# The layer-0 rounds as one body run 17 times, in a new order, on one core

## The chip, the core and the metric

The kernel runs on one core of a Trainium2 chip. The metric is the device time of one execution in microseconds (us). The core has a matmul engine (TensorE, PE in the rows; its weight loads are PEld), VectorE (DVE), ScalarE (ACT), GpSimd (POOL), and SyncE (SP), which here only issues transfers. Each engine works through its own list of instructions in order; they wait for each other by semaphores.

## The reference, cut to what matters

Eight batches of 256 tokens of width 256, a context of 64 rows per batch. Layer 0 is a cross attention with 16 heads followed by a sparse feed-forward with 48 kept experts, of which each token uses 8; layer 1 is a second cross attention and a feed-forward with 8 experts of which each token uses 2.

```python
x = x + L0_xattn(layernorm(x), ctx, mask0, ...)   # q, k, v with bias; clip; softmax; Wo; layernorm of delta
x = x + L0_ffn(layernorm(x), gate, gate_up, down, old_to_new)
x = x + L1_xattn(layernorm(x), ctx, ctx, mask1, ...)
x = x + L1_ffn(layernorm(x), router, gate_up, down)

def L0_xattn(h, c, mask, ...):
    q, k, v = heads(h @ Wq.T + bq), heads(c @ Wk.T + bk), heads(c @ Wv.T + bv)
    p = softmax(clip(where(mask > 0.5, q @ k.T / 4, -1e4), -50, 50))
    d = clip(rs, 0, 0.3) * ((p @ v) @ Wo.T + bo)
    return (d - mean(d)) / sqrt(var(d) + eps) * gamma + beta

def L0_ffn(x, ...):
    logits = where(old_to_new == -1, -inf, x @ gate.T)
    top_v, top_i = top_k(softmax(logits), 8)      # weights divided by their sum
    # each expert takes its first 96 tokens: gather, silu(g) * u, down, scatter-add
```

## The kernel before

Three stretches follow each other. First the layer-0 rounds: for each batch b, layer norm, queries, scores, exp, clip, product with the values (pv), output projection, the second layer norm, residual (x1), the third layer norm (h), gate logits, top 8, and the slot of each token in its expert's list. Then the sparse experts: 12 groups of 4 experts, whose rows GpSimd gathers and adds back in memory by indirect transfers. Then layer 1. Only the first stretch is changed, and what is loaded and prepared for it.

The rounds are a software pipeline. On each engine `body(b, stages)` lists functions of up to five consecutive batches. Letters name the stage: `a_` (stage 0, batch b) is layer norm and queries, `b_` (stage 1, batch b-1) attention up to `b_gamma`; `b_x1`, `b_h`, `c_T`, `c_l`, `c_top`, `c_sel` (stage 2, batch b-2) residual, h, logits and top 8; `c_weight`, `c_count`, `c_pos`, `c_choice`, `c_high`, `c_low`, `c_value` (stage 3, batch b-3) counts and one-hot tables; `d_slots` (stage 4, batch b-4) the slot matmuls. Bodies 0 to 4 fill up, 5 to 7 are full, 8 to 11 drain. ScalarE, VectorE and SP run some of them as hardware loops (`Fori`).

The order around the change is set by hand, by the order of the calls in each `body`. What waits for what is in each function's `at_least` lines. On PE a full body is: scores 0 and 1, counts, scores 2 and 3, slots and the transpose of the weights, `b_pv`, `c_pos`, `c_T`, `a_T`, `b_denT`, `c_l`, `a_q`, `b_spread`, `a_q`, `b_o`. So scores, exp (ScalarE, `b_exp`), clip (GpSimd, `b_clip`), pv, denominators (`b_den`, `b_denT`, `b_rden`, `b_spread`), `b_att`, the projection `b_o` and its bias-add `b_delta` of one batch all stand in one body. The scores of four head blocks share two PSUM banks (1 and 2), so block 2 waits for the exp of block 0. PSUM has eight banks: 0 queries, 1 and 2 scores and denominators, 3 pv, 4 slots, 5 spread and projection, 6 and 7 routing. `prob`, `attT`, `delta`, `k_blk`, `xbeta` and `h_rows` have one buffer each.

Ahead of the rounds PE computes both halves of the layer-0 keys; the value matmuls (`values(0)` to `values(3)`, two batches each) stand in body 1 between the scores, and PE waits for all four before the first pv. SP loads x of batch 0 and the weights, then x of batches 1 to 7 one after the other, then zeroes the accumulation rows, loads expert weights, and only then starts storing x1 and h_rows.

## Time and profile before

| what | value |
|---|---|
| median of 3 runs | 632.95 us (632.71 to 639.23) |
| the profiled execution's time | 634.56 us |
| its span, first to last instruction | 632.7 us |
| mean granted TensorE clock | 0.866 of 2.4 GHz |
| PE busy | 516.4 us (82%), 3362 instructions |
| DVE busy | 398.0 us (63%) |
| ACT busy | 235.8 us (37%) |
| POOL busy | 319.7 us (51%) |

Times in rows are us from the first instruction. Busy shares are means over stretches with different limits; what a change in the rounds is worth has to be read in the rounds. Each fp32 matmul shows as two records.

### The profile page before, as it was taken

Reading aid. Unit: us, or ns where it says so; the run is one execution under the profiler, and the core shown is the slowest. Engines: PE = TensorE matmul, PEld = TensorE weight load, DVE = VectorE, ACT = ScalarE, POOL = GpSimd, SP = SyncE. Lnnn points to the kernel's source line nnn. Section 1 sums busy time; section 2 is a strip of 40 time slices with the busy share of each in tenths; the row PEclk is TensorE's granted clock in tenths of the full one; section 3 lists DMA queues with packets and bytes.
Section 4 is the critical chain, followed back from the end, with each engine's and each line's share of the span. In section 5 each row is a group of like instructions: output and inputs, shape, how many; then the busy total and the mean of one; then the engine's idle time right before and its main releaser. Section 6 shows DMA issues by size and latency. Waiting matters only on the chain.

```text
span 632.7 us, 10742 instructions
## 1 busy us (share of the span) xinstructions
PE 516.4 (82%) x3362; PEld 405.1 (64%) x3362; DVE 398.0 (63%) x1187; ACT 235.8 (37%) x493; POOL 319.7 (51%) x387
## 2 busy tenths in 40 slices
PE   4867899999767767667565289999999999999984
PEld 2645676667454756656454034688888888898984
DVE  4456687888864322122124959888888887887663
ACT  1224343444210221111111024566666657574441
POOL 5354255544212577777777548544444443443321
PEclk9988787788855786776677599999999999999999
DMA  6379211100113495667644443000000000000000
GB/s 195 84 221 316 101 38 34 32 26 20 38 37 99 135 233 144 142 171 180 154 71 53 67 124 108 1 2 18 2 18 1 18 2 18 0 18 19 0 18 18
DMA packets 34583, 47.07 MB, mean 74 GB/s; under 512 B 6830, under 2 KB 28342, under 8 KB 34534
## 3 DMA queue, kind: packets, MB, share of 16 engines
q1 hardware_dynamic: 24998, 35.50, 17.7%
q0 software_dynamic: 7680, 10.33, 9.8%
q10 hardware_dynamic: 1856, 0.63, 0.4%
q8 instruction: 26, 0.43, 0.3%
q14 instruction: 23, 0.19, 0.1%
HBM read 32.51 MB, written 13.92 MB: 73 GB/s over the span
## 4 chain that ended last, share of the span: by engine, by line
PE 51%; DMA 16%; POOL 9%; issue 9%; DVE 7%; SPq 5%; ACT 2%; POOLq 0%; DVEq 0%; ACTq 0%
PE bank L95 7%; PE bank L97 6%; PE bank L96 6%; PE bank L1236 5%; DMA x_all<-in_x 4%; DMA sum_scratch<-x_all,give 3%; DMA sum_scratch<-y_b,give 3%; DMA sum_scratch<-y_a,give 3%; PE bank L1166 2%; POOL prob L467 2%; PE bank L1217 2%; PE bank L1251 2%; PE bank L1269 2%; POOL sum_scratch L554 2%; PE bank L1238 2%
## 5 line engine op out<-in xcount | busy, mean ns | idle before, releaser
L613 POOL TENSOR_TENSOR act_low<-act,act_high 128x256 fp32r<-128x256 f32 x64 | 47.1, 737 | 103.1 <-ACT act_high L863 99.0
L95 PE MATMUL bank<-hT,gu_all_cut 128*128 128x256 f32 x256 | 75.0, 293 | 0.4 <-DVE act L1857 0.4
L96 PE MATMUL bank<-hT_low,gu_all_cut 128*128 128x256 f32 x256 | 71.8, 281 | 0.0
L1869 DVE SCALAR_TENSOR_TENSOR delta<-bank,share_c,delta 128x256 f32<-128x256 f32 x112 | 49.0, 479 | 33.9 <-PE bank L97 33.6
L467 POOL TENSOR_SCALAR prob<-prob,hi,lo 128x512 f32<-128x512 f32 x32 | 28.4, 892 | 64.4 <-ACT prob L679 64.4
L97 PE MATMUL bank<-hT,late_cut 128*128 128x256 f32 x192 | 53.7, 280 | 0.0
L95 PEld LDWEIGHTS bank<-hT,gu_all_cut 128*128 128x128 f32 x256 | 48.2, 188 | 1.9 <-issue 1.1
L96 PEld LDWEIGHTS bank<-hT_low,gu_all_cut 128*128 128x128 f32 x256 | 48.2, 188 | 0.2
L1166 PE MATMUL bank<-xbT,late 128*96 128x96 f32 x256 | 39.5, 347 | 7.9 <-DVE xbT L1693 7.2
L1166 PEld LDWEIGHTS bank<-xbT,late 128*96 128x96 f32 x256 | 37.8, 257 | 9.9 <-DVE xbT L1693 4.7
L603 POOL TENSOR_TENSOR prob<-prob,rden 128x512 f32<-128x512 f32 x32 | 33.9, 1064 | 18.4 <-DVE rden L1779 18.4
L95 PE MATMUL bank<-down_all_cut,act_high 128*128 128x256 f32 x128 | 38.7, 302 | 5.0 <-DVE delta L1869 4.6
L858 ACT ACTIVATE silu<-bank 128x256 f32<-128x256 f32 x64 | 23.8, 381 | 50.7 <-PE bank L97 50.6
L1714 DVE TENSOR_TENSOR act<-silu,bank 96x192 f32<-96x192 f32 x24 | 8.4, 350 | 51.7 <-ACT silu L787 51.7
L97 PEld LDWEIGHTS bank<-hT,late_cut 128*128 128x128 f32 x192 | 36.3, 189 | 0.0
L97 PE MATMUL bank<-down_all_cut,act_low 128*128 128x256 f32 x128 | 36.0, 281 | 0.0
L1236 PE MATMUL bank<-k_blk,qT 128*128 128x512 f32 x64 | 34.0, 613 | 1.4 <-ACT qT L827 1.4
L863 ACT ACTIVATE act_high<-act 128x256 fp32r<-128x256 f32 x64 | 26.4, 412 | 22.2 <-DVE act L1857 22.0
L1693 DVE COPY xbT<-bank 128x384 f32<-128x384 f32 x12 | 6.7, 558 | 44.2 <-PE bank L1153 44.1
L1857 DVE TENSOR_TENSOR act<-silu,bank 128x256 f32<-128x256 f32 x64 | 25.9, 406 | 9.1 <-ACT silu L858 8.4
L1062 PE MATMUL bank<-xb_a,y_b 128*96 128x96 bf16 x128 | 26.3, 364 | 6.4 <-DVE xb_a L1569 6.4
L95 PEld LDWEIGHTS bank<-down_all_cut,act_high 128*128 128x128 f32 x128 | 24.0, 188 | 9.7 <-POOL act_low L613 6.1
(242 smaller groups left out, 1428.0 us busy)
## 6 DMA issues: line engine op xcount, KB each, us to landing
late<-in_gu SPq DMA_DIRECT2D x8, 768.0 KB, 5.2
late<-in_down SPq DMA_DIRECT2D x8, 384.0 KB, 4.8
x_all<-in_gu SPq DMA_DIRECT2D x4, 768.0 KB, 5.1
sum_scratch<-zrow SPq DMA_DIRECT2D x18, 128.0 KB, 2.2
x_all<-in_x SPq DMA_DIRECT2D x8, 256.0 KB, 2.7
gu_all<-in_gu SPq DMA_DIRECT2D x8, 256.0 KB, 8.7
sum_scratch<-x_all SPq DMA_DIRECT2D x8, 256.0 KB, 2.4
rows_scratch<-h_rows SPq DMA_DIRECT2D x8, 256.0 KB, 2.2
```

The source lines that it names most:

```text
L95: pe.matmul(out, left[0].bitcast(F32R), right[0].bitcast(F32R), start=start, stop=False)
L96: pe.matmul(out, left[0].bitcast(F32R), right[1].bitcast(F32R), start=False, stop=False)
L97: return pe.matmul(out, left[1].bitcast(F32R), right[0].bitcast(F32R), start=False, stop=stop)
L467: pool.tensor_scalar(v, v, hi[:, b:b + 1], lo[:, 0:1], ALU.min, ALU.max).then_inc(S["clip_set"], 1)
L603: pool.tensor_tensor(v, v, rden1[:, u, :, None].broadcast_to([P, 8, CTX]), ALU.mult)\
L613: pool.tensor_tensor(act1_low[e % 2][:].bitcast(F32R), act1[e % 2][:], act1_high[e % 2][:], ALU.subtract)\
L863: act.activation(act1_high[e % 2][:].bitcast(F32R), act1[e % 2][:], ACT.Copy).then_inc(S["act1h_set"], 1)
L1062: mm = pe.matmul(banks[4][0:CAP, 0:2 * NEW], hot_low[:, j, :, k], hot_value[:, j, :, :, k], start=first, stop=True, skip_group_check=True)
L1166: mm = pe.matmul(banks[2 + e // 2][0:INTER0, o:o + CAP], gu0[h][:, k, e, INTER0 * s:INTER0 * s + INTER0], xbT[:, k, CAP * e:CAP * e + CAP] ...
L1236: pe.matmul(o, qT[:, m, P * j:P * j + P], k1_blk[:, m].rearrange("p h c -> p (h c)"), start=True, stop=False)
L1857: dve.tensor_tensor(act1[e % 2][:], silu1[e % 2][:], banks[5 + e % 2][:, SEQ:2 * SEQ], ALU.mult)\
L1869: ins = dve.scalar_tensor_tensor(o_rows[:, j, :], banks[7][:, D * j:D * j + D], share_c[:, j, e:e + 1], before, ALU.mult, ALU.add)
```

## The change

- Each engine has one `body(n)`, run for n = 0 to 16 (`BATCH + DEPTH0`) and written out in full; a stage's batch is n minus its own offset. PE has scores at n-3, pv at n-4, transposes of h and all routing at n-6, slots at n-8; VectorE has statistics at n, hs at n-1, attention at n-4, x1 and logits at n-5, routing at n-6, the one-hot tables at n-7.
- The order of the calls in the bodies of PE, VectorE, ScalarE and GpSimd is new; `a_stat`, `b_delta`, `b_x1` and `c_top` are cut in two or three calls so that others stand between statistics and aggregation.
- The scores use four banks, one per head block (`SCORE0_BANK`), shared in time with other uses: 2 with the denominators, 0 with the projection, 5 with pv, 3 with queries, transposed denominators and counts. Bank 1 holds transposes and spread, 7 and 6 routing. The waits follow.
- The second half of the keys and the value matmuls stand in rounds 2 and 3, the constant tables of VectorE in round 3. PE runs 16 matmuls on ones at the start, before the first weights.
- SP issues x of batch 1 and five small loads that ScalarE issued before; x1 and h_rows of batch 0 are stored before the zeroing, of batch 1 before the expert weights, of batch 2 between the two halves of the layer-1 expert weights.

```diff
+DEPTH0 = 9
+SCORE0_BANK = (2, 0, 5, 3)
+VALUE0_BANK = (3, 0, 5, 6)
```
SP, after the loads of x:
```diff
             sp.dma_start(rows_d[TOKENS:PADROWS, :], zrow[:]).then_inc(S["zero_out"], 16)
             for k in range(2):
                 sp.dma_start(sums_d[k][TOKENS:PADROWS, :], zrow[:, 0:D]).then_inc(S["zero_out"], 16)
@@ -347,17 +369,7 @@
                 sp.dma_start(sums_d[1][P * k:P * k + P, :], zrow[:, 0:D]).then_inc(S["zero_out"], 16)
...
             load_w0(0, 1)
-            for e in range(E1):
+            for e in range(E1 // 2):
                 load_w1(e)
-            store_x1(0)
-            with sp.Fori(0, BATCH - 1) as i:
-                store_x1(i + 1)
-                store_w(i)
+            store_w(0)
+            store_x1(2)
+            for e in range(E1 // 2, E1):
+                load_w1(e)
+            store_w(1)
+            for b in range(3, BATCH):
+                store_x1(b)
+                store_w(b - 1)
             store_w(BATCH - 1)
```
GpSimd, the body:
```diff
-            def body(b, stages=range(5)):
-                if 1 in stages:
-                    b_clip(b - 1, 0)
-                    b_clip(b - 1, 1)
-                if 2 in stages:
-                    b_rstd(b - 2)
-                if 1 in stages:
-                    b_clip(b - 1, 2)
-                    b_clip(b - 1, 3)
-                if 2 in stages:
-                    b_rstd2(b - 2)
...
+            def body(n):
+                if 0 <= n - 4 < BATCH:
+                    b_clip(n - 4, 3)
...
+                if 0 <= n - 3 < BATCH:
+                    a_keys(n - 3)
+                if 0 <= n - 5 < BATCH:
+                    b_rstd(n - 5)
+                if 0 <= n - 1 < BATCH:
+                    a_rstd(n - 1)
...
+                if n == 2:
+                    pool.memset(v_blk[0], 0.0).then_inc(S["vblk_zero"], 1)
+                if n == 3:
+                    pool.wait_ge(S["bound_set"], 1)
+                if n == 4:
+                    pool.wait_ge(S["rs_set"], 3)
+                if 0 <= n - 4 < BATCH:
+                    b_beta(n - 4)
+                if 0 <= n - 5 < BATCH:
+                    b_rstd2(n - 5)
+                if 0 <= n - 3 < BATCH:
+                    b_clip(n - 3, 0)
+                    b_clip(n - 3, 1)
+                    b_clip(n - 3, 2)
```
ScalarE, the new body and the loop:
```diff
+            def body(n):
+                if 0 <= n - 4 < BATCH:
+                    b_spread(n - 4)
+                    b_num(n - 4)
+                if 0 <= n - 3 < BATCH:
+                    b_exp(n - 3, 0)
+                    b_exp(n - 3, 1)
+                if 0 <= n - 6 < BATCH:
+                    c_wT(n - 6)
+                if 0 <= n - 3 < BATCH:
+                    b_exp(n - 3, 2)
+                    b_exp(n - 3, 3)
+                if 0 <= n - 5 < BATCH:
+                    c_hT(n - 5)
+                if 0 <= n - 2 < BATCH:
+                    a_q(n - 2)
...
+                if 0 <= n - 3 < BATCH:
+                    b_den(n - 3)
+                if 0 <= n - 6 < BATCH:
+                    c_w(n - 6)
+                if 0 <= n - 5 < BATCH:
+                    c_exp(n - 5)
+                if 0 <= n - 1 < BATCH:
+                    a_hsT(n - 1)
```
PE, start, waits of the scores, and the new body (as it then stands, the old one left out):
```diff
+            pe.wait_ge(S["place_set"], 1)
+            keep_busy(pe, banks[6][:, :], ones_b, 16)
             pe.wait_ge(S["ctx_in"], 16)
-            pe.wait_ge(S["kv_w_in"], 32)
-            for m in range(KC):
+            pe.wait_ge(S["kv_w_in"], 16)
+
+            def keys(m):
...
             def b_s(b, j):
 
-                at_least(pe, S["exp_set"], 4 * b + j - 1)
                 if j == 0:
                     at_least(pe, S["q_set"], 2 * b + 2)
                     at_least(pe, S["k_set"], 2 * b + 2)
+                    at_least(pe, S["den0_set"], b)
+                elif b == 0:
+                    if j < 3:
+                        pe.wait_ge(S["v_set"], 2 * j + 2)
+                elif j == 1:
+                    at_least(pe, S["exp_set"], 4 * b - 2)
+                    at_least(pe, S["delta_set"], b - 1)
+                elif j == 2:
+                    at_least(pe, S["num_set"], b)
+                else:
+                    at_least(pe, S["rden0_set"], b)
+                    at_least(pe, S["countT_set"], b - 2)
                 for m in range(KC):
```
```diff
+            def body(n):
+                if 0 <= n - 6 < BATCH:
+                    c_T(n - 6)
+                if 0 <= n - 3 < BATCH:
+                    a_q(n - 3, 0)
+                if 0 <= n - 6 < BATCH:
+                    c_l(n - 6)
+                if 0 <= n - 3 < BATCH:
+                    a_q(n - 3, 1)
+                if n == 3:
                     values(2)
+                if 0 <= n - 4 < BATCH:
+                    b_pv(n - 4)
+                if 0 <= n - 8 < BATCH:
+                    d_slots(n - 8, 0)
+                if 0 <= n - 2 < BATCH:
+                    a_T(n - 2)
+                if n == 2:
                     pe.wait_ge(S["cdup_set"], 2)
                     pe.wait_ge(S["q_w_in"], 48)
                     values(0)
+                    values(1)
+                    keys(1)
+                    pe.wait_ge(S["wq_in"], 16)
+                if 0 <= n - 4 < BATCH:
+                    b_denT(n - 4)
+                if 0 <= n - 3 < BATCH:
+                    b_s(n - 3, 0)
+                    b_s(n - 3, 1)
+                if 0 <= n - 8 < BATCH:
+                    d_slots(n - 8, 1)
+                if n == 6:
                     pe.wait_ge(S["place_set"], 5)
                     pe.wait_ge(S["map_set"], 5)
+                if 0 <= n - 6 < BATCH:
+                    c_count(n - 6)
+                if 0 <= n - 4 < BATCH:
+                    b_spread(n - 4)
+                if 0 <= n - 6 < BATCH:
+                    c_wT(n - 6)
+                if 0 <= n - 3 < BATCH:
+                    b_s(n - 3, 2)
+                    b_s(n - 3, 3)
+                if n == 3:
+                    values(3)
+                if 0 <= n - 6 < BATCH:
+                    c_pos(n - 6)
+                if 0 <= n - 4 < BATCH:
+                    b_o(n - 4)
+
+            keys(0)
+            pe.wait_ge(S["cst_in"], 16)
+            for n in range(BATCH + DEPTH0):
```
VectorE's new body is of the same kind:
```diff
+            def body(n):
+                if 0 <= n - 6 < BATCH:
+                    c_sel(n - 6)
+                if 0 <= n - 5 < BATCH:
+                    b_x1(n - 5)
+                if 0 <= n - 4 < BATCH:
+                    b_rden(n - 4)
+                if 0 <= n - 7 < BATCH:
+                    c_high(n - 7)
...
+                    b_aggr_h(n - 5)
+                if 0 <= n - 6 < BATCH:
+                    c_count(n - 6)
+                if 0 <= n - 7 < BATCH:
+                    c_low(n - 7)
+                if 0 <= n - 4 < BATCH:
+                    b_att(n - 4)
+                if 0 <= n - 1 < BATCH:
+                    a_norm(n - 1)
+                if 0 <= n - 5 < BATCH:
+                    b_h(n - 5)
+                if n < BATCH:
+                    a_stat(n)
+                if n == 2:
```

The order on three engines shows what the lists of calls become. On PE, in a full round of the kernel before, from the transposes of h to the next scores (L1015 transposes h, L942 hs, L988 the denominators; L997 is spread, L1005 the projection, L961 scores):

```order
L1015 MATMUL bank<-cst,h_rows 128x128 x4
L942 MATMUL bank<-cst,hs 128x128 x4
L988 MATMUL bank<-cst,den 128x128 x2
L1022 MATMUL bank<-gate,hT 128x128 x4
L948 MATMUL bank<-hsT,wq 128x256 x2
L997 MATMUL bank<-cst,spread 128x128 x4
L948 MATMUL bank<-hsT,wq 128x256 x2
L1005 MATMUL bank<-wo,attT 128x256 x4
L961 MATMUL bank<-qT,k_blk 128x256 x4
```

In the changed kernel, a full round from the transposes of hs on (L959 hs, L1019 denominators, L992 scores, L1103 slots, L1070 to L1073 counts, L1029 spread, L1080 weights):

```order
L959 MATMUL bank<-cst,hs 128x128 x4
L1019 MATMUL bank<-cst,den 128x128 x2
L992 MATMUL bank<-qT,k_blk 128x256 x4
L1103 MATMUL bank<-xb_a,y_b 96x96 x8
L1070 MATMUL bank<-ones_b,selsum 128x128
L1073 MATMUL bank<-tri,sel 128x128
L1070 MATMUL bank<-ones_b,selsum 128x128
L1072 MATMUL bank<-ones_b,sel 128x128
L1073 MATMUL bank<-tri,sel 128x128
L1029 MATMUL bank<-cst,spread 128x128 x4
L1080 MATMUL bank<-cst,wsel 128x128 x2
L992 MATMUL bank<-qT,k_blk 128x256 x4
```

Between the transposed denominators and spread now stand two score blocks, half the slots and the counts, where one logits group and half the queries stood; the projection follows after more of the scores.

On VectorE, from the bias-add of the projection on, before:

```order
L1430 TENSOR_TENSOR delta<-bank,bo 128x512
L1434 BN_STATS stat_d<-delta 128x6 x2
L1438 BN_AGGR mv_d<-stat_d 128x2 x2
L1443 SCALAR_TENSOR_TENSOR dgam<-delta,mv_d,gamma 128x256 x2
L1501 TENSOR_TENSOR wsel<-expl,sel 128x128 x2
L1504 RECIPROCAL rdn<-den 128x2
L1451 SCALAR_TENSOR_TENSOR x_all<-dgam,rstd_d,xbeta 128x256 x2
L1455 BN_STATS stat_h<-x_all 128x6 x2
L1459 BN_AGGR mv_h<-stat_h 128x2 x2
```

and after, from the same bias-add (L1469):

```order
L1469 TENSOR_TENSOR delta<-bank,bo 128x512
L1583 MAX key<-key 128x8 x2
L1585 TENSOR_SCALAR part<-key 128x16
L1588 TENSOR_SCALAR high<-part 128x16
L1590 CAST high_b<-high 128x16
L1591 SCALAR_TENSOR_TENSOR low_b<-high,key 128x16
L1475 BN_STATS stat_d<-delta 128x6 x2
L1519 TENSOR_TENSOR logit<-bank,unkept 128x256
L1481 BN_AGGR mv_d<-stat_d 128x2 x2
L1525 MAX top<-logit 128x8 x2
L1528 TENSOR_SCALAR ntop<-top 128x2
L1486 SCALAR_TENSOR_TENSOR dgam<-delta,mv_d,gamma 128x256 x2
```

The choice of the routing batch now stands between bias-add and statistics, logits between statistics and aggregation, top 8 before gamma; the weights and x1 come a good deal later.

On GpSimd, one round before (L467 clip, L479 to L484 the rstd of delta, L461 keys, L473 xbeta):

```order
L467 TENSOR_SCALAR prob<-prob,hi,lo 128x512 x2
L479 TENSOR_SCALAR ve_d<-mv_d,rs 128x2
L482 TENSOR_TENSOR ve_d<-ve_d,half 128x2
L484 TENSOR_SCALAR rstd_d<-ve_d,rs 128x2
L467 TENSOR_SCALAR prob<-prob,hi,lo 128x512 x2
L448 TENSOR_SCALAR ve_h<-mv_h 128x2
L450 TENSOR_TENSOR rstd_h<-ve_h,half 128x2
L448 TENSOR_SCALAR ve_a<-mv_a 128x2
L450 TENSOR_TENSOR rstd_a<-ve_a,half 128x2
L461 TENSOR_TENSOR k_blk<-early,cst 128x2x64 x2
L473 TENSOR_TENSOR xbeta<-x_all,beta 128x256 x2
```

and one after (L481 clip, L475 keys, L493 to L498 the rstd of delta, L487 xbeta):

```order
L481 TENSOR_SCALAR prob<-prob,hi,lo 128x512 x4
L475 TENSOR_TENSOR k_blk<-early,cst 128x2x64 x2
L493 TENSOR_SCALAR ve_d<-mv_d,rs 128x2
L496 TENSOR_TENSOR ve_d<-ve_d,half 128x2
L498 TENSOR_SCALAR rstd_d<-ve_d,rs 128x2
L462 TENSOR_SCALAR ve_a<-mv_a 128x2
L464 TENSOR_TENSOR rstd_a<-ve_a,half 128x2
L487 TENSOR_TENSOR xbeta<-x_all,beta 128x256 x2
L462 TENSOR_SCALAR ve_h<-mv_h 128x2
L464 TENSOR_TENSOR rstd_h<-ve_h,half 128x2
```

The four clips in a row are blocks 0 to 2 at the end of a round and block 3 at the head of the next, ahead of the keys and the rstd of delta, which before stood between clips 1 and 2.

## Rows read from the trace of the kernel before

**Rows 1.** Chain of waits around the last slot matmuls: start, us, what.

```profile
195.56 3.13 PE bank L1062 x16
198.70 5.84 PE bank L1138 x8
```

**Rows 2.** Busy time in one full round: PE, PEld, DVE, ACT, POOL, PEclk, DMA, GB/s.

```profile
134.98:153.87 18.89, 18.09 (x116) 13.09 (x116) 15.68 (x54) 7.51 (x21) 9.11 (x15) 0.82 0.10 31
```

**Rows 3.** The same view, two stretches of that round by TensorE clock.

```profile
134.00:138.70 4.70, 4.33 (x28) 3.63 (x27) 3.57 (x12) 2.17 (x4) 3.53 (x6) 0.98 0.00 0
138.70:145.20 6.50, 6.27 (x48) 3.86 (x48) 5.00 (x17) 1.26 (x3) 4.79 (x9) 0.50 0.25 83
```

**Rows 4.** Timeline of PE near the start: values, first pv, second pv.

```profile
16.93 1.89 PE L932 MATMUL bank<-early,cdup 128*128 128x256 f32 x8
...
28.88 0.64 PE L974 MATMUL bank<-prob,early 128*32 128x256 f32 x8 [1.11 <-DVE early L1580]
...
30.20 0.61 PE L981 MATMUL bank<-prob,cst 128*32 128x256 f32 x8
...
44.78 1.08 PE L974 MATMUL bank<-prob,early 128*32 128x256 f32 x8 [3.74 <-POOL prob L467]
```

**Rows 5.** Waits, 60 to 80 us: VectorE for the store of h_rows.

```profile
DVE h_rows L1466 <- DMA rows_scratch<-h_rows: 4.5, 1, 4.5
```

**Rows 6.** Timeline of PE: pv of a full round, and the last pv.

```profile
140.09 1.08 PE L974 MATMUL bank<-prob,early 128*32 128x256 f32 x8 [0.23 <-POOL prob L467]
...
142.65 1.08 PE L981 MATMUL bank<-prob,cst 128*32 128x256 f32 x8
...
158.99 1.08 PE L974 MATMUL bank<-prob,early 128*32 128x256 f32 x8
```

**Rows 7.** Timeline of VectorE from one bias-add to the next.

```profile
134.00 0.68 DVE L1430 TENSOR_TENSOR delta<-bank,bo 128x512 f32<-128x512 f32 x1
...
137.11 0.48 DVE L1501 TENSOR_TENSOR wsel<-expl,sel 128x128 f32<-128x128 f32 x2
...
138.46 1.11 DVE L1451 SCALAR_TENSOR_TENSOR x_all<-dgam,rstd_d,xbeta 128x256 f32 x2 [0.80 <-POOL rstd_d L484]
...
140.90 0.41 DVE L1511 TENSOR_SCALAR countT<-bank 128x256 bf16<-128x256 f32 x1
...
141.23 0.75 DVE L1400 BATCH_NORM_STATS2 stat<-x_all 128x6 f32 x2
...
142.49 0.73 DVE L1466 TENSOR_SCALAR h_rows<-x_all,mv_h,rstd_h 128x256 f32 x2
...
143.82 0.89 DVE L1410 TENSOR_SCALAR hs<-x_all,mv_a,rstd_a 128x256 f32 x2 [0.60 <-POOL rstd_a L450]
...
144.89 0.26 DVE L1517 TENSOR_SCALAR off<-bank 128x96 f32<-128x96 f32 x1 [0.18 <-PE bank L1052]
...
147.49 0.35 DVE L1418 RECIPROCAL rden<-bank 128x32 f32<-128x32 f32 x1
147.76 0.49 DVE L1549 TENSOR_TENSOR xb_a<-k_blk,high_b 128x768 bf16<-128x768 bf16 x1
...
148.17 0.41 DVE L1473 TENSOR_TENSOR logit<-bank,unkept 128x256 f32<-128x256 f32 x1
...
149.34 0.69 DVE L1425 TENSOR_TENSOR attT<-attT,bank 128x512 f32<-128x512 f32 x1
149.94 0.08 DVE L1486 MATCH_VALUE_LOAD left<-top,logit 128x8 f32 x1
...
151.19 0.95 DVE L1557 TENSOR_TENSOR y_b<-k_blk,low_b 128x1536 bf16<-128x1536 bf16 x1
...
152.97 0.68 DVE L1430 TENSOR_TENSOR delta<-bank,bo 128x512 f32<-128x512 f32 x1
```

**Rows 8.** Waits in a full round: VectorE for its own statistics (three such rows).

```profile
DVE mv_d L1438 <- DVE stat_d L1434: 0.3, 1, 0.3
```

**Rows 9.** Transfers of the first 70 us: last of the first eight loads.

```profile
gate<-in_gate SPq DMA_DIRECT2D x1, 128.0 KB, 9.6
```

420 lines of the change are left out of this document (178 added, 242 removed), and 2 rows, old and new, of the table S.

## The prediction

> **What bounds the kernel now.** I read four views. The chain of waits, taken from the back, shows three stretches: layer-0 rounds until the last slot matmuls at 195.56, a sparse-expert stretch whose chain runs through key and expert matmuls and scatters, and layer 1. [rows 1] shows the seam: slot matmuls at 195.56, the layer-1 keys right behind them at 198.70. The diff leaves everything behind the seam as it is. So the one quantity to forecast is the start of the last slot matmuls; what it moves by, the end moves by.
>
> Next the busy time of one full round, 134.98 to 153.87 [rows 2]: 18.89 us, in which TensorE (PE) is busy 18.09 and VectorE (DVE) 15.68, ScalarE and GpSimd under half. Full rounds are nearly bound by PE. The same round cut by clock [rows 3]: 4.7 us at 0.98, then 6.5 us at 0.50 (the 1.2 GHz level), with PE busy 6.27 of these 6.5. Part of PE's work is therefore work at half clock.
>
> Then the start: the first product of probabilities and values (pv, L974) is at 28.88, the second at 44.78 after a wait of 3.74 us for GpSimd's clip [rows 4]. That second round has no routing work at all and still takes 16 us. The reader is to see that a light round costs nearly what a full one does: scores, exp, clip, pv, denominators, spread, output projection and the bias-add all of one batch stand in one round, so its latency, not its work, sets the time. Last, one wait of 4.5 us of DVE for a store of h_rows that stands behind weight loads [rows 5].
>
> **The new rounds, part by part.** Here n is the round and b a batch; pv(b) stands in round b+4.
>
> *PE's work in a full round.* Nothing is added or removed, so I start from 18.09. The pv group took 3.64 us at half clock (140.09 to 142.65+1.08) [rows 6] and 1.93 at full clock (28.88 to 30.20+0.61) [rows 4]: 1.7 less if the clock holds. So PE needs between 16.4 and 18.1. It no longer waits inside a round for exp (four score banks) or for spread and attT (other work stands between).
>
> *DVE's work.* From one bias-add (134.00) to the next (152.97) are 18.97 us [rows 7]. Of these 0.80 and 0.60 are waits for GpSimd, in the rows' brackets, and three of 0.3 for its own bn_stats [rows 8] go, because something now stands between statistics and aggregation (stat_d, stat_h, stat). That leaves 16.7. From the starts in [rows 7]: delta to gamma 3.1, rden 0.3, attT 0.6, x1 and its statistics 2.4, h 0.7, logit and top 1.2, sel 1.25, weight 0.55, count 0.33, position and choice 2.6, hot_high 0.4, hot_low and values 1.8, the next batch's statistics and hs 2.0.
>
> *Full rounds (n=8 to 10).* PE between 16.4 and 18.1, DVE 16.7, and what they wait for each other. DVE's rden needs the pv of its round and its count the matmuls after that; with DVE about 1 us behind PE both are there. I take the middle of PE's bounds, 17.25, and 0.35 for waits: 17.6, bounds 16.7 (no waits, full clock) and 18.9 (as long as now). The last of the three has no new queries: 17.2.
>
> *Light rounds.* n=4 and n=5 have on PE: query projection 2.0, pv 1.9, transposes and scores 4, spread 0.6, projection 2.0: 10.4. DVE needs about 6 and 10, less. n=6 adds transposes of h, logits, counts and positions: PE 13.7; DVE 14.6 (the list above without hot_high, hot_low, values): 14.4. n=7 has all of DVE: 16.7. The clip that made PE wait 3.74 us [rows 4] is covered: between the last scores of a batch and its pv stand positions, output projection and two query projections, at least 4 us against exp 0.6 and a clip of about 0.9. Here the bound from below is this sum, from above 2 us more for each of three rounds, if the clock falls in them (what pv and its neighbours lose in [rows 6]).
>
> *Start.* The value matmuls (some 2 us a group, 1.89 busy in [rows 4]) move ahead: values(0), values(1) and the second half of the keys stand before the first query projection, which also waits for values(0) to be read. PE can start them only when the last of the first eight loads has landed, near 14 us (9.6 us after an issue at 4) [rows 9]. 14 + 2 + 2 + 2.3 (keys) = 20; query projection 22.3; values(2) 24.3; transposes and four scores 27.2; values(3) 29.2. Round 4 begins at 29.2 and pv(0) at 31.2 where it was 28.88: 2.3 later, bounds 0 and 5. The tables on DVE (2 to 3 us) lie beside the value matmuls.
>
> *Sum to the last pv.* 29.2 + 10.4 + 10.4 + 14.4 + 16.7 + 17.6 + 17.6 + 17.2 = 133.5, plus transposes and logits 1.8: pv(7) at 135.3. Now it is at 158.99 [rows 6]. So 23.7 earlier. The 4.5 us store wait is inside this: in the new order of SP the h_rows store of one batch is ahead of the weight loads, and the next b_h is a round later.
>
> *Drain.* From pv(7) to the last slot matmuls now 36.6 us (158.99 to 195.56), a chain with hardly any other work. In the new order five drain rounds interleave stages of batches 4 to 7, DVE in the front. Working along DVE from 133.5: bias-add, choice, statistics, logits, gamma of round 10 to 138.6; round 11 about 14.8 to 153.4 (all but next-batch statistics, plus 0.8 of wait for a pv at half clock); round 12 to the end of choice(6) 9.7: 163.1; logit(7) waits for PE's transposes and logits at half clock: 165; round 13, sel to choice(7), 7.6: 172.6; hot_high, hot_low, values 2.3: 175. So 39.6 against 36.6: 3 lost. Bounds: 0 and 7 (a further 4 for waits between engines at half clock).
>
> *GpSimd and ScalarE.* Both stay under half busy; the new order puts keys and the clip of block 3 at the round's head. The rstd_d chain (about 1.5 us on GpSimd) gets top, gamma and sel, 3 us, as cover on DVE. Cost nothing; if GpSimd were held by a late clip, x1 would wait up to 0.8 as now.
>
> *SP and loads.* The zero stores and weight loads go 10 to 20 us later than now; they are needed after 195 and have landed by about 100. Nothing. Three hardware loops become written-out rounds; the rows show no wait at a loop's edge, so nothing.
>
> *Net.* 23.7 - 3 = 20.7 earlier. I take 1.2 back for waits the order creates that I haven't found: 19.5. The profiled execution took 634.56 with a span of 632.7; the difference carries over, and 634.56 lies 1.6 above the median 632.95. The forecast is against the median: 632.95 - 19.5 = 613.5.
>
> **The clock, weighed.** In [rows 3] the clock falls to 0.50 at 138.7 after 4.7 us in which PE was busy 4.33 of the time: no pause went before it, but the slot matmuls of 96 columns did. The Trainium skill, page "TensorE: Matmul & The Clock Gate", section "HAM oscillation — how this bites in real kernels", puts the half clock down to idle gaps between groups of matmuls. By that rule the new order, which removes the gaps, keeps the full clock. By the row it falls in each round with slot matmuls.
>
> **Rivals.**
> A, *the clock stays up* (mechanism: the slot matmuls now stand in two pieces with others between, so they don't bring the clock down). Rounds 8 to 10 then take 16.7: 0.9 + 0.9 + 0.5 = 2.3 less, and pv and logits in the drain 1.7 + 0.9 less, with the 1.2 unspent: 6.1 in all, 607.4. For it: no pause left. Against: in [rows 3] it fell in a stretch without a pause. This is also what the skill's rule would do.
>
> B, *latency still sets the round*. Waits on single buffers (prob, attT, delta, k_blk have one copy each) keep light rounds at 13 and full ones at 18.5: 2.6 + 2.6 + 1.7 + 0.9 + 0.9 + 1.3 = 10 back: 623.5. For it: 16 us between the first two pv. Against: the stages are in different rounds.
>
> C, *slower*. One mechanism: prob is one buffer, exp of a batch waits for pv of the one before, and GpSimd's clip 3 is the first instruction of its next round, ahead of keys and rstd. If PE waits there each time, a round can't be shorter than scores to pv to scores. The seven rounds from 29.2 to 133.5 average 14.9; the gain is gone at 17.7, and at today's 19 they end at 162, 29 later: 632.95 + 9 = 642. Decides from a mean of 17.7. Against: 4 us of cover at a price of 1.5.
>
> D, *it doesn't do what it says* or the end is held by something else: a load or store moved later holds the experts: no change, 633.
>
> **How the numbers follow.** Forecast 0.66, A 0.14, B 0.12, C 0.04, D 0.04. Range: the forecast's own bounds (full rounds -2 to +4, light rounds +6, start -2 to +3, drain -3 to +4) won't all fall together; with A and B taken in, 606 to 624. A measurement of this kernel tells about 1% from no change. Faster by over 1% (under 626.6): the forecast, A, B: 0.91. Within 1%: 0.05. Slower: 0.04.
>
> **What would show it.** Right: pv(0) near 31, pv(1) near 42, pv(7) near 135, slot matmuls near 175; rounds 4 and 5 about 10.4 long; no wait of PE for prob over 1 us; DVE busy over 90% of rounds 7 to 10; no DVE wait for the h_rows store. Wrong: PE waiting for attT or k_blk each round, DVE waiting for rstd_d or rden over 1 us, drain over 44 us, or a first gather that isn't right behind the slots.

## The result, and the profile after

The changed kernel took 596.63 us (median of 4 runs, 595.78 to 602.20) against 634.57 for the kernel before on the same chip: a ratio of 0.9412 (95% interval 0.9371 to 0.9453), 38 us faster. Measured again twice, each time beside the kernel before, it took 601.02 against 632.98 (ratio 0.9455, 0.9416 to 0.9493) and 596.32 against 632.65 (0.9431, 0.9400 to 0.9461); the 16 runs of the three lie between 594.95 and 606.03 with a median of 597.2. Ratios and intervals leave out the runs that took over 1.5% more than the fastest of their kernel, here the one of 606.03. Forecast were 613.5, 606 to 624.

The profiled execution took 595.78, its span 593.9, mean clock 0.895. The chain of waits around the last slot matmuls, which answers to [rows 1] (start, us, what):

```profile
158.88 3.13 PE bank L1103 x16
162.01 5.09 PE bank L1175 x8
```

They start 36.7 us earlier than in [rows 1]; behind them the kernel is 2.1 us shorter (435.0 against 437.1), with the same program. That difference says nothing: with the same program this stretch took 434.9 to 438.7 us in the profiles of the experiments. So the change acts ahead of the seam, as forecast; its size is what was missed. Timeline of TensorE: pv(0), which answers to 28.88 in [rows 4], and pv(7), which answers to 158.99 in [rows 6]:

```profile
31.19 0.64 PE L1004 MATMUL bank<-prob,early 128*32 128x256 f32 x8
...
119.70 0.64 PE L1004 MATMUL bank<-prob,early 128*32 128x256 f32 x8
```

From the first pv to the last are 88.5 us, where they were 130.1: 41.6 gained. The start loses 2.3, the drain from pv(7) to the last slots loses 2.6 (39.2 against 36.6). The rounds from one output projection's end to the next, n = 4 to 10, in the view that [rows 2] is from (stretch, length, busy PE, PEld, DVE, ACT, POOL, clock, DMA share, GB/s):

```profile
29.37:38.66 9.29, 9.25 (x75) 6.33 (x74) 5.57 (x22) 5.00 (x10) 6.79 (x12) 1.00 0.39 105
38.66:47.95 9.29, 9.25 (x75) 6.28 (x74) 7.43 (x21) 4.99 (x10) 8.31 (x15) 1.00 0.16 56
47.95:60.05 12.10, 11.85 (x101) 8.64 (x100) 11.19 (x40) 6.78 (x18) 9.37 (x17) 1.00 0.80 262
60.05:73.13 13.08, 12.34 (x100) 8.57 (x99) 12.88 (x47) 7.16 (x20) 9.31 (x15) 1.00 1.01 313
73.13:88.56 15.43, 14.97 (x117) 11.66 (x116) 15.15 (x54) 7.50 (x20) 10.01 (x16) 1.00 0.53 161
88.56:103.25 14.69, 14.69 (x117) 11.77 (x116) 14.41 (x50) 7.49 (x20) 9.21 (x14) 1.00 0.13 41
103.25:117.33 14.08, 14.08 (x113) 11.17 (x112) 13.80 (x49) 6.90 (x19) 8.95 (x14) 1.00 0.13 42
```

The reader is to see three things. All seven stretches are at clock 1.00. In the last ones TensorE and VectorE are both busy nearly throughout. In n = 8 and 9 TensorE has the work that kept it busy for 18.09 us of 18.89 in [rows 2] (117 records against 116); VectorE has 54 instructions in n = 8, as there, but only 50 and 49 in n = 9 and 10, where no next batch needs statistics and hs. And the light rounds, 15.9 us and more before, are close to the sum of TensorE's work (9.25 busy of 9.29).

The longest waits from 73 to 117 us (who waits for whom: total, times, longest) are waits of engines with little to do; no wait of TensorE for prob and none of VectorE is in the list, where the kernel before had those of [rows 4] and [rows 6] (TensorE) and of [rows 7] and [rows 8] (VectorE):

```profile
POOL ve_d L493 <- DVE mv_d L1481: 9.0, 3, 3.7
ACT qT L700 <- PE bank L968: 6.3, 3, 2.1
ACT hT L681 <- PE bank L1051: 6.2, 3, 2.2
POOL xbeta L487 <- DVE x_all L1494: 4.8, 3, 1.9
```

### The profile page after: what moved, and what is told of

Its sections match the earlier page's. It is cut to its first block, busy times and chain, and to the rows that moved or that the text cites. A ratio compares the mean times of both kernels' runs of the same rounds, so it can differ in the third digit from the quotient of the medians.

```text
span 593.9 us, 10633 instructions
## 1 busy us (share of the span) xinstructions
PE 499.5 (84%) x3378; PEld 397.0 (67%) x3378; DVE 391.5 (66%) x1187; ACT 234.5 (39%) x494; POOL 323.3 (54%) x387
## 4 chain that ended last, share of the span: by engine, by line
PE 53%; DVE 14%; DMA 14%; issue 10%; POOL 6%; ACT 2%; SPq 1%; POOLq 0%; DVEq 0%; ACTq 0%
PE bank L98 8%; PE bank L100 7%; PE bank L99 7%; PE bank L1273 5%; DMA sum_scratch<-x_all,give 5%; DMA sum_scratch<-y_a,give 4%; POOL sum_scratch L568 2%; PE bank L1254 2%; PE bank L1288 2%; PE bank L1306 2%; DMA gate<-in_gate 2%; PE bank L1275 2%; PE bank L1203 2%; PE bank L948 2%; PE bank L1103 2%
## 5 line engine op out<-in xcount | busy, mean ns | idle before, releaser
L1203 PE MATMUL bank<-xbT,late 128*96 128x96 f32 x256 | 35.8, 324 | 7.5 <-DVE xbT L1757 6.8
L1203 PEld LDWEIGHTS bank<-xbT,late 128*96 128x96 f32 x256 | 34.2, 235 | 9.4 <-issue 4.4
L481 POOL TENSOR_SCALAR prob<-prob,hi,lo 128x512 f32<-128x512 f32 x32 | 27.0, 852 | 3.9 <-ACT prob L687 3.8
L554 POOL DMA_INDIRECT xb_a<-rows_scratch,take x16 | 15.5, 966 | 24.1 <-DVE take L1739 19.5
```

Of the source, the lines that this page charges most:

```text
L481: pool.tensor_scalar(v, v, hi[:, b:b + 1], lo[:, 0:1], ALU.min, ALU.max).then_inc(S["clip_set"], 1)
L1203: mm = pe.matmul(banks[2 + e // 2][0:INTER0, o:o + CAP], gu0[h][:, k, e, INTER0 * s:INTER0 * s + INTER0], xbT[:, k, CAP * e:CAP * e + CAP] ...
```

## The experiments

Times are medians of all runs, with the ratio to the kernel before measured beside them and its 95% interval; that kernel took 632.7 to 634.6. Labels beginning with b edit the kernel before, with a the changed one. Where the unedited changed kernel was not measured beside an edited one, differences are against its 597.2; as its own median moved between 596.3 and 601.0, such a difference below 5 us says little.

### What bounded the rounds before

**b_queries_twice** and **a_queries_twice** put the same work into both:

```diff
-                for k in range(KC):
+                for k in (*range(KC), *range(KC)):
                     mm = pe.matmul(banks[...][:, SEQ * m:SEQ * m + SEQ], wq0[:, k, ...], hsT[:, k, :],
```

> The kernel before with the same edit: 1.75 us of TensorE work more in each of eight rounds, in a stretch without a wait between transposes and output projection. Theory 'rounds before are a chain through TensorE, so any work on it shows' (my reading of 18.09 busy in 18.89): +12 to +14, 646 to 648. Rival 'the chain passes the queries by on other engines (spread waits for ScalarE, VectorE)': +4 to +9. Rival 'clock': the added work keeps the clock up longer and pays for part of itself: under +9 with a clock that falls less.

> The changed kernel with the query matmuls of layer 0 done twice (the same result): 1.75 us of TensorE work more in each of rounds 3 to 10, at full clock. Theory 'TensorE is the bound of every round': all of it shows, 7 to 8 rounds by 1.75: +12 to +14, 609 to 611. Theory 'VectorE is the bound of the full rounds': rounds 7 to 10 have 0 to 0.9 us of slack each, so +7 to +10: 604 to 607. Theory 'latency': under +4.

Measured: 644.03 (ratio 1.0187, 1.0140 to 1.0235), 10.5 more than before; 609.91 (0.9654, 0.9595 to 0.9712), 12.7 more than the changed kernel. Before, six of the seven rounds from pv to pv grew, by 1.2 to 2.0 us, 1.6 in the mean; the one with the store wait of [rows 5] became shorter by 2.7 (21.92 to 19.26), as it reached the store later and no longer waited. After, the light rounds grew by 1.6 to 1.7 (9.29 to 11.02), the full ones by 0.8 (15.40 to 16.20) and 1.5 (14.66 to 16.13). The queries are on the path in both. The 10.5 of the kernel before lie between the two sums that were expected, because of that one round.

**b_few_slots** and **a_few_slots** take TensorE work away at another place; the sums of seven of eight choices are left out, so the experts get other rows, as many as before:

```diff
-                for k in range(TOPK):
+                for k in range(1):
                     first = isinstance(b, int) and (b, j, k) == (0, 0, 0)
```

> The kernel before with the same edit. Full rounds 4 to 7 lose 2.7 us of TensorE work each, and the last slots 2.7. Theory 'narrow matmuls bring the clock down there': the clock stays at 1.00 in these rounds, 2.7 more, and if work is the bound they fall from 18.4 to 13.5. Theory 'latency is the floor' (the two light rounds took 16.4 and 16.0 at full clock with fillers): they fall to 16, so 10 in four rounds and 2.7 at the end: 620 to 624. Rival 'waits bring it down': it falls in these rounds as in the light ones, behind a longer wait for the clip; rounds of 17 to 18: 625 to 630.

> The changed kernel with one slot matmul in eight (the first of the eight choices; the sums of the other seven are left out, so the experts get other rows, as many as before). TensorE loses 2.7 us in rounds 8 to 12 and at the very end; VectorE keeps all its work. Theory 'VectorE stands right behind TensorE in the full rounds' (13.80 busy in a round of 14.08): rounds 8 to 10 fall by 0.3 to 1.0 each, the end by 2.7: 591 to 593. Rival 'TensorE alone is the bound': 2.7 in each of rounds 8 to 10 and at the end: 584 to 587.

Measured: 627.81 (0.9929, 0.9898 to 0.9959), so 4.9 less, of which 2.5 are the shorter last slots. Of what was expected, the price of the third case is the nearest, and neither of the others holds: the four full rounds did not get shorter (74.22 us together against 74.34). The round ahead of them, with the wait for the store, did (21.92 to 19.37). Two of its full rounds, pv to pv:

```profile
100.14:118.43 18.29, 15.00 (x101) 9.80 (x102) 15.26 (x55) 7.62 (x20) 9.16 (x15) 0.87 0.11 33
118.43:137.38 18.95, 16.16 (x101) 10.86 (x101) 15.74 (x55) 7.51 (x20) 9.11 (x15) 0.77 0.10 31
```

The same two of the kernel before:

```profile
102.86:121.79 18.93, 18.16 (x116) 13.04 (x116) 15.68 (x55) 7.61 (x20) 9.11 (x15) 0.77 0.10 31
121.79:140.09 18.30, 17.04 (x116) 12.26 (x116) 15.27 (x55) 7.62 (x20) 9.17 (x15) 0.87 0.10 32
```

37.24 us against 37.23, with 4.0 us less work of TensorE. The work has turned into a wait, here in its timeline:

```profile
81.42 1.08 PE L974 MATMUL bank<-prob,early 128*32 128x256 f32 x8 [1.81 <-POOL prob L467]
```

This is the finding that my reading lacked. The slots stand between scores and pv, where TensorE would else wait for exp and clip; the queries stand between pv and the next scores, where nothing else runs. I read a round before as a loop: the latency from scores to pv, plus the work from pv to the next scores. That TensorE is busy 18.09 of 18.89 us comes in part from work that lies beside that latency; such a busy share is no bound.

**a_few_slots** gave 596.11 (0.9452, 0.9391 to 0.9513), 1.1 below 597.2: nothing gained that can be told from none, and neither expectation (584 to 587, 591 to 593) holds. Its rounds 8 and 9:

```profile
76.47:94.52 18.05, 15.49 (x103) 11.03 (x102) 17.11 (x63) 7.50 (x20) 10.22 (x16) 0.81 0.31 103
94.52:107.33 12.81, 12.62 (x103) 9.29 (x102) 12.53 (x42) 7.16 (x20) 8.70 (x13) 1.00 0.14 45
```

In the first the clock fell, in the second it didn't, and 12.81 us is what is left then, where the unedited one has 14.66. So the work is on the path when the clock holds: 1.85 of 2.7 us show, with VectorE busy 12.53 of 12.81. The fall in the other round took more than that back.

### Distance between the steps of a batch

**a_scores_late** puts scores and exp of a batch back into the round of its pv. ScalarE's order is changed to match, the wait of block 1 is for the delta one batch later, and `b_o` no longer waits for the next batch's exp. On PE:

```diff
                     c_T(n - 6)
+                if 0 <= n - 4 < BATCH:
+                    b_s(n - 4, 0)
+                    b_s(n - 4, 1)
                 if 0 <= n - 6 < BATCH:
                     c_l(n - 6)
+                if 0 <= n - 4 < BATCH:
+                    b_s(n - 4, 2)
+                    b_s(n - 4, 3)
...
-                    b_s(n - 3, 0)
-                    b_s(n - 3, 1)
...
-                    b_s(n - 3, 2)
-                    b_s(n - 3, 3)
```

> The changed kernel with the four score blocks and the exp of a batch moved into the round of its pv, ahead of the query projection; the rest of the order and the four score banks stay. Between the last score block and pv stand then only the two halves of the query projection (1.75 us of TensorE) instead of half a round. Theory 'distance' (the changed kernel gains because the steps of one batch lie in different rounds): pv waits for the clip in every round, exp 0.6 a block on ScalarE and 0.9 a block on GpSimd one after the other, about 3 us behind the last scores: light rounds go from 9.3 to 12 or more, full ones from 14.7 to 16.5 or more, and the clock falls in some: 612 to 625. Rival 'four banks and the order of the rest are the gain': waits of under 1 us a round: 597 to 603.

Measured: 634.15 (ratio 1.0008, 0.9969 to 1.0047), beyond the 612 to 625 of the theory 'distance'. The whole gain is gone, with four banks, nine rounds and the new SP order in place. Rounds pv to pv are 15.68, 17.13, 16.63, 17.78, 21.42, 19.37 and 16.94. Their clocks are 0.83, 0.90, 0.99, 1.00, 0.82, 0.94 and 1.00. The third and the fourth, at full clock:

```profile
65.23:81.86 16.63, 13.38 (x101) 9.37 (x100) 12.45 (x48) 6.89 (x18) 7.30 (x13) 0.99 0.58 191
81.86:99.64 17.78, 13.32 (x101) 9.38 (x100) 14.69 (x53) 7.39 (x20) 9.51 (x16) 1.00 0.62 203
```

TensorE is busy 13.3 to 13.4 of 16.6 to 17.8 us; the same rounds of the changed kernel take 12.09 and 13.14. It waits for an exp, denominators, spread and delta, one small wait at each hand-over:

```profile
79.96 1.97 PE L968 MATMUL bank<-hsT,wq 128*128 128x256 f32 x8 [1.25 <-ACT prob L687]
...
85.39 0.22 PE L1068 MATMUL bank<-ones_b,selsum 128*128 128x128 bf16 x1 [0.65 <-DVE rden L1454]
...
86.82 0.66 PE L1029 MATMUL bank<-cst,spread 128*128 128x128 f32 x4 [0.99 <-ACT spread L728]
...
93.24 1.10 PE L992 MATMUL bank<-qT,k_blk 32*128 32x256 f32 x4 [1.04 <-DVE delta L1466]
```

The order of this kernel was not fitted to the shorter distance, so its time is not the least that this distance allows; but in these two rounds it shows the mechanism at full clock.

**a_two_banks** lets blocks 2 and 3 use the banks of 0 and 1 again; the projection, which shares bank 0, then waits for all four exps of the next batch:

```diff
-SCORE0_BANK = (2, 0, 5, 3)
+SCORE0_BANK = (2, 0, 2, 0)
...
-                    at_least(pe, S["exp_set"], 4 * b - 2)
+                    at_least(pe, S["exp_set"], 4 * b)
...
+                if j > 1:
+                    at_least(pe, S["exp_set"], 4 * b + j - 1)
...
-                    at_least(pe, S["exp_set"], 4 * b + 6)
+                    at_least(pe, S["exp_set"], 4 * b + 8)
```

> The changed kernel with the scores in two banks in turn (2, 0, 2, 0), so that block 2 waits for the exp of block 0 and block 3 for that of block 1, and the projection for all four. If the four banks matter: each round waits 0.5 to 1.5 us more, 4 to 10 us over eight rounds. If the space between the blocks (counts, spread, weights) covers exp already: under 1 us, since some 3 us stand between blocks 1 and 2; block 3 follows block 2 and waits only for exp of block 1, long done.

Measured: 612.17 (0.9639, 0.9577 to 0.9701), 15 us slower than the changed kernel, where 4 to 10 were expected. Waits of TensorE for exp from 34 to 77 us:

```profile
PE bank L1042 <- ACT prob L687: 1.6, 2, 0.8
...
PE bank L994 <- ACT prob L687: 1.0, 3, 0.4
```

Waits of 0.4 to 0.8 us are not 15. But the clock fell ahead of pv(0), which comes 3.5 us later (34.67), and in each of the next three rounds (means of 0.87, 0.78 and 0.88); pv(0) to pv(4) took 56.0 us instead of 45.2. The last three rounds, at full clock, took 15.5, 15.3 and 14.0, where the changed kernel has 15.4, 14.7 and 13.2. In none of the three profiles of the unedited kernel did the clock fall in these early rounds, so the falls go with the added waits; that the waits bring them about is likely, and no run separates the two.

### The order of the stores

**a_old_stores** puts the eight weight loads of layer 1 ahead of the first store again:

```diff
-            store_x1(0)
...
-            store_x1(1)
...
-            for e in range(E1 // 2):
+            for e in range(E1):
                 load_w1(e)
-            store_w(0)
-            store_x1(2)
...
+            store_x1(0)
```

> The changed kernel with SyncE's old order: all eight layer-1 weight loads ahead of the first store of layer-0 rows. Theory 'part of the gain is that VectorE no longer waits for the h_rows store' (4.5 us in the kernel before): it waits again in round 5 or 6, 1 to 4 us, and the clock may fall there: 598 to 602. Rival 'the next use of h_rows is a round later now, so the store has landed anyway': no change, 595 to 598.

Measured: 611.52 (0.9644, 0.9600 to 0.9687) against 601.02 of the unedited kernel measured beside it: 10.5 slower, where 1 to 4 were expected. One wait of VectorE explains it, here beside that of the kernel before:

```profile
68.69 0.73 DVE L1506 TENSOR_SCALAR h_rows<-x_all,mv_h,rstd_h 128x256 f32<-128x256 f32 x2 [10.08 <-DMA rows_scratch<-h_rows]
...
68.87 0.74 DVE L1466 TENSOR_SCALAR h_rows<-x_all,mv_h,rstd_h 128x256 f32<-128x256 f32 x2 [4.52 <-DMA rows_scratch<-h_rows]
```

The round with it takes 23.29 us instead of 12.09. Both waits end at the same time, 68.7 and 68.9 us, as the store lands behind the same loads; the faster kernel stands at this point earlier and waits 10.08 us where the kernel before waited 4.52.

### TensorE or VectorE

**a_stats_twice** takes one statistic again, into a spare tile:

```diff
                 for j in range(ST):
+                    dve.bn_stats(spare6[:, ST * b + j, :], delta[:, j, :])
+                for j in range(ST):
                     dve.bn_stats(stat6_d[:, j, :], delta[:, j, :]).then_inc(S["stat_d"], 1)
```

> The changed kernel with the statistics of the bias-add (stat_d) taken twice, the second time into a spare tile: 0.67 us of VectorE work more in each of rounds 4 to 11. Theory 'in full rounds VectorE stands right behind TensorE' (DVE 13.80 busy of 14.08 in round 10, 12.88 of 13.08 in round 7): +0.4 to +0.7 in rounds 7 to 11, and as much in the drain, nothing in rounds 4 to 6: +2.5 to +4. Rival 'TensorE alone is the bound, VectorE has slack everywhere but the drain': +0.7 to +1.3.

Measured: 605.12 (0.9559, 0.9530 to 0.9588), 4.1 more than the 601.02 of the unedited one measured beside it; without the run of 606.03, which its ratio of 0.9455 leaves out too, that is 599.29 and the difference 5.8. The two profiles both have a fall in rounds 7 and 10, and from pv(0) to the last slots they differ by 3.6 us (137.0 against 133.4), within the +2.5 to +4 expected; the rival's +0.7 to +1.3 does not hold. In the profile the stretch from pv(0) to pv(1) stays (9.29 to 9.30), from pv(1) to pv(2) it grows by 0.6 (10.72 to 11.35), from pv(5) to pv(6) by 0.8 to 1.0 (14.66 and 14.48 to 15.44); there VectorE is busy 15.09 us of 15.44:

```profile
97.24:112.68 15.44, 14.92 (x117) 11.72 (x116) 15.09 (x54) 7.50 (x20) 8.77 (x13) 1.00 0.12 39
```

In the round from pv(1) none was expected. With a_queries_twice: in the first round TensorE is the bound; later both engines stand so close that work added to either shows for the most part.

### The clock

**b_filled** puts short matmuls of ones ahead of TensorE's waits in the kernel before. They start new sums in the bank of the slot sums, so part of these is lost and the experts get other rows, as many as before:

```diff
+                    keep_busy(pe, banks[4][:, 256:512], ones_b, 0 if first else 3)
                     b_s(b - 1, 2)
...
+                    keep_busy(pe, banks[4][:, 256:512], ones_b, 6 if b > 3 else 24)
                     b_pv(b - 1)
```

> The kernel before, with short bf16 matmuls of ones (256 columns, into columns that nothing reads) in front of the waits of TensorE: 3 ahead of score blocks 2 and 3 each, 3 ahead of the logits, 6 ahead of pv (24 in the three first rounds). Theory 'clock' (the waits of 0.3 to 3.7 us on the attention chain bring the clock down once per round, and the new order gains a good part of its 38 us by keeping it up): the clock stays at 1.00 through most of the rounds, a full round falls from 18.9 to 17 or less, 10 to 15 us in all: 620 to 625. Theory 'latency' (what the half clock slows lies beside waits, so it costs little): the clock rises, the rounds stay at 18 to 19: within 3 us of 634. Theory 'narrow matmuls' (the slot matmuls alone bring the clock down): it falls in each full round all the same, and the fillers cost up to 1 us a round: 634 to 640.

Measured: 638.35 (1.0064, 1.0020 to 1.0109), 4.9 more than the kernel before and inside the 634 to 640 of the third theory. From 47 to 80 us the clock stands at 1.00, and a light round still takes 16 us:

```profile
47.75:63.74 15.99, 15.99 (x128) 11.67 (x127) 9.98 (x29) 6.62 (x17) 8.37 (x13) 1.00 1.02 339
```

That round of the kernel before:

```profile
44.78:62.73 17.95, 14.12 (x94) 9.58 (x94) 11.23 (x36) 6.85 (x17) 9.36 (x15) 0.79 0.99 307
```

TensorE is busy throughout with the added matmuls, but they are not what ends the round. GpSimd's last clip does, which ends at 63.69, and pv follows at 63.74:

```profile
61.76 1.93 POOL L467 TENSOR_SCALAR prob<-prob,hi,lo 128x512 f32<-128x512 f32 x2
```

The neighbour went from 15.90 to 16.40; there the 24 matmuls of ones themselves held pv back, until 47.75, where the clip had ended at 46.15. So the clock cost this light round some 2 us, perhaps a little more, as matmuls of ones stand ahead of its scores too. It wasn't what made the light rounds long: the changed kernel needs 9.3 and 10.7 for these two. In the full rounds it fell all the same (means of 0.84 to 0.96). In the first of them it fell among the slot matmuls, with no pause ahead in the profile: TensorE was busy 7.24 of the 7.24 us before.

```profile
73.66:80.90 7.24, 7.24 (x41) 5.12 (x41) 6.55 (x21) 4.26 (x12) 3.26 (x6) 0.99 0.04 8
```

**b_slots_apart** moves the slots of half 0 ahead of score block 2 in the kernel before, **a_slots_joined** puts both halves side by side in the changed one:

```diff
 # b_slots_apart, body of PE
+                if 4 in stages:
+                    d_slots(b - 4, 0)
                 if 1 in stages:
                     b_s(b - 1, 2)
 # a_slots_joined, body of PE
-                if 0 <= n - 8 < BATCH:
-                    d_slots(n - 8, 0)
...
                 if 0 <= n - 8 < BATCH:
+                    d_slots(n - 8, 0)
                     d_slots(n - 8, 1)
```

> The kernel before with the first half of the slot matmuls moved ahead of score block 2, so that two score blocks and the transpose of the weights stand between the halves. Clock theory: the granted clock no longer falls in rounds 4 to 7 and each is about 2.7 us shorter (what the pv, position and transpose matmuls lost), 8 to 13 us in all. If the kernel's pauses set the clock: it still falls, within 2 us; if the clip is then uncovered, the pv waits up to 1.5 us more a round.

> The changed kernel with both halves of the slot matmuls in one piece after the first two score blocks (16 matmuls in a row, some 3.1 us) instead of two pieces of 1.5 us. Clock theory (the joined piece of narrow matmuls brings TensorE to 1.2 GHz, as in the kernel before): the granted clock falls to 0.5 in each of rounds 8 to 10, each becomes 2 to 3 us longer, 6 to 9 us in all. Pause theory (only waits bring it down): nothing falls, within 1 us of the changed kernel.

Measured: 634.77 (1.0021, 0.9998 to 1.0045), no effect, and the clock still fell once a round; and 603.37 (0.9483, 0.9423 to 0.9543). In the latter's profile it fell in rounds 8 and 10, which became 4.0 and 5.6 us longer. That a joined piece brings the clock down isn't shown: the runs that follow have falls without any edit.

**a_again** and **a_third** are the changed kernel, unedited.

> The changed kernel once more, unedited, for its spread and for the clock in a second profile. In the profile of the lighter drain kernel the clock fell at 69.9 to 76.7 us, ahead of any edited instruction, where the first profile of the changed kernel held 1.00; pv(4) came 3.3 us later. Theory 'the clock of a round is not fixed by the program': the time spreads over 595 to 602, and a low run has no fall and a high one has one or two in the rounds, at 3 to 4 us each. Rival 'it is fixed by the program': 1.00 from 19 to 127 us again and a spread under 1.5 us.

> The changed kernel once more, unedited, as the partner of the run with matmuls of ones in rounds 7 and 10 to 13. From ten runs in two calls: 596 to 606 us, median near 600.

Measured: 601.02 (596.29 to 606.03) and 596.32 (594.95 to 598.36). The spread of 10 us bears out the theory that the program does not fix the clock of a round. Round 7, then round 10, in the profile of a_again, which took 603.82:

```profile
64.73:81.44 16.71, 15.47 (x100) 11.11 (x99) 16.06 (x59) 7.28 (x20) 9.99 (x16) 0.80 1.03 305
...
111.19:128.72 17.53, 16.84 (x104) 12.98 (x103) 14.19 (x49) 6.90 (x19) 7.53 (x11) 0.71 0.10 33
```

and in the first profile of the changed kernel, which took 595.78:

```profile
63.29:76.43 13.14, 12.40 (x101) 8.63 (x100) 12.97 (x42) 7.16 (x20) 9.99 (x15) 1.00 1.02 302
...
106.49:119.70 13.21, 12.52 (x104) 9.91 (x103) 13.03 (x43) 6.90 (x19) 8.22 (x11) 1.00 0.14 44
```

The same program, one with two falls, one with none: the rounds with a fall became 3.6 and 4.3 us longer. The end did not move by the sum of them. In a_again the last slots come 7.2 us later (166.06 against 158.88), of which 1.5 were there at pv(0), so the two falls cost 5.7. The profile of a_third has one fall, in round 10, which took 17.40 instead of 13.21. Its pv(0) is at 30.92, and its last slots start only 1.9 us later than in the first profile:

```profile
123.60:160.76 37.16, 28.75 (x174) 24.09 (x174) 32.77 (x125) 9.25 (x34) 8.96 (x16) 0.70 0.16 46
```

The drain behind that round took 37.2 us instead of 39.2: TensorE's round 10 was 4.2 us longer, but VectorE's bias-add of n = 10 came only 2.3 later (121.27 against 118.93): in the first profile VectorE stood 1.6 us behind TensorE there, in this one it waited 2.1 for it. In the first profile the clock held in all seven rounds, in the two others it didn't, so this full clock is partly luck. The Trainium skill, page "TensorE: Matmul & The Clock Gate", section "HAM oscillation — how this bites in real kernels", puts the half clock down to idle gaps between groups of matmuls. The traces agree in part: round 7, where it fell, has TensorE waiting behind VectorE (12.40 busy of 13.14 even without a fall), and in a_few_slots it fell between 83.3 and 84.0, behind a wait of 1.87 that ended at 82.83; but in b_filled it fell without a gap.

**a_steady**, **a_drain_busy** and **a_drain_light** add matmuls of ones: the first in rounds 7 and 10 to 13, the others only in the drain, many and fewer.

```diff
+                if n in (7, 10, 11, 12):
+                    keep_busy(pe, banks[4][:, 256:512], ones_b, 10 if n == 12 else 4, start=n == 7)
                 if 0 <= n - 6 < BATCH:
                     c_wT(n - 6)
```

> The changed kernel, with the same kind of matmuls (512 columns, into a bank that is free by then) in the last five rounds, ahead of TensorE's waits. In the profile of the changed kernel the output projection of batch 7 took 3.55 us, its logits 2.1, the last slot matmuls 3.1 and the layer-1 keys behind them 4.2, at half clock. Theory 'clock is bought by work, whatever work': it stays up in the drain, these give back 1.9 + 0.5 + 1.5 on the chain, perhaps 1 more on the keys, 3 to 6 us: 591 to 594. Rival 'the drain hangs on VectorE': most of that turns into waits for VectorE, under 1.5 us: 595 to 597. Rival 'narrow matmuls': the slot matmuls pull the clock down behind the fillers, and the fillers stand in the way: 597 to 599.

> As the changed kernel with matmuls of ones in the drain, but fewer: none ahead of counts, choice weights and positions of the last batch, 5 in place of 9 ahead of the last slots. With the many, the output projection of batch 7 took 1.99 instead of 3.75, the logits 1.16 instead of 2.08, and 1.1 us of a gain of 1.9 was lost again behind the matmuls of ones themselves. Theory 'the drain's half clock can be bought back': 593 to 595, below the changed kernel by 1.5 to 3. Rival 'it can't: VectorE and the chain between the engines take it back': 596 to 597.

> The changed kernel with short matmuls of ones (256 columns, added into columns of the slot bank that nothing reads) where its profiles show the clock to fall: 4 ahead of counts and 4 ahead of the choice weights in rounds 7, 10 and 11, 10 ahead of the weights in round 12, 3 ahead of logits in rounds 11 to 13 and of positions in rounds 11 and 12. They cost at most 0.4 us each where TensorE has no slack. Theory 'a fall costs 3.6 to 4.3 us and follows the pauses behind VectorE in rounds 7 and 10': fewer falls, a narrower spread, 595 to 598 where the changed kernel in the same call has 597 to 601. Rival 'falls don't follow these pauses': the same spread as the changed kernel, at the same or a slightly longer time.

Measured, in the order of the texts above: 597.54 (0.9422), 595.40 (0.9409), and 594.86 (0.9411, 0.9377 to 0.9446) against 596.32 (0.9431) of the unedited kernel beside it. From pv(7) to the last slots, first a_drain_busy, then a_drain_light:

```profile
120.48:159.30 38.82, 37.72 (x222) 26.21 (x222) 33.85 (x133) 9.25 (x34) 8.80 (x16) 0.91 0.18 58
...
122.39:158.61 36.22, 32.53 (x200) 24.14 (x199) 33.88 (x134) 9.31 (x34) 8.79 (x16) 0.86 0.16 50
```

then the changed kernel:

```profile
119.70:158.88 39.18, 30.18 (x175) 24.87 (x174) 34.08 (x133) 9.25 (x34) 8.95 (x16) 0.69 0.14 41
```

A clock of 0.91 instead of 0.69 buys 0.4 us with many matmuls of ones, 0.86 buys 3.0 with fewer. In a_drain_busy VectorE is done at 157.8 and the last slots start at 159.30, behind nine matmuls of ones. So half clock does cost the drain up to 3 us, and the matmuls that hold it up cost part of that again. In a_drain_light VectorE is busy 33.88 of 36.22 and waits 1.1, so little more is to be had from the clock there. None of this shows in the times: 597.54 and 595.40 lie within the spread of the unedited kernel. a_steady is the fastest median of all, but its interval and that of its partner overlap, and its spread (592.60 to 598.40) is not narrower: not told apart. In its profile round 7 held the clock and round 10 lost it in part (0.89).

### Two without an effect on the time

**b_written_out** runs rounds 5 to 7 of ScalarE and VectorE written out in place of `Fori`; **a_no_ones** drops the 16 matmuls of ones at the start.

```diff
 # b_written_out, ScalarE and VectorE
-            with act.Fori(5, BATCH) as b:
+            for b in range(5, BATCH):
 # a_no_ones, PE
-            keep_busy(pe, banks[6][:, :], ones_b, 16)
```

> The kernel before with rounds 5 to 7 of ScalarE and VectorE written out instead of run as a hardware loop. Loop theory (VectorE's 16.7 us per round, read in round 7, held register work of the loop): VectorE's round gets 1 to 2 us shorter in rounds 5 to 7 and the kernel 2 to 5 us faster. Rival (it is TensorE's clock and the waits of the attention chain that set these rounds): under 1 us.

> The changed kernel without the 16 matmuls of ones ahead of the first loads. Theory 'TensorE is at half clock anyway when the context has landed, and the value matmuls wait for loads': no change, within 0.5 us. Rival 'they bring the clock up for the first key and value matmuls': pv(0) comes later by 1 to 2 us, and so does the end.

Measured: 634.06 (0.9981, 0.9952 to 1.0010), and 600.47 (0.9469, 0.9440 to 0.9497) beside 601.02, with pv(0) at 31.53, between the 30.92 and 32.65 of unedited profiles. Neither is told apart from no change.

## Why the prediction was wrong

The direction and the seam were right, and so was the mechanism of the light rounds: latency set them before, work sets them after. The size was about half of what came: 19.5 forecast; 38, 32 and 36 measured. By its own steps:

- *Rounds*: the step that failed. Forecast for n = 4 to 10 were 10.4, 10.4, 14.4, 16.7, 17.6, 17.6, 17.2, together 104.3; they took 9.29, 9.29, 12.10, 13.08, 15.43, 14.69, 14.08, together 88.0. These 16.3 us are the miss in the profile (36.7 earlier at the last slots, 20.7 forecast). 8.2 of them lie in n = 8 to 10, 5.9 in n = 6 and 7, 2.2 in n = 4 and 5, and each group has its own term.
- *n = 8 to 10, "PE needs between 16.4 and 18.1"*: this took busy time for work and gave back the clock of pv alone. Counted from start to start, one full round before (18.89) and after (14.69) differs by 4.2 us: pv 3.57 to 1.86, positions 1.00 to 0.54 and transposes of h 0.77 to 0.46, 2.5 for the clock in these three; the rest is spread over small waits, some of which busy time hides, because the modelled end of a matmul lies 0.1 to 0.2 us behind the start of the next. The work of a full round at full clock is 14.1 to 14.7.
- *n = 6 and 7, "DVE 16.7"*: VectorE's sum was a little too high, and more of the miss is that it was taken as the length of TensorE's round. From one bias-add to the next VectorE took 12.2 us in n = 6 and 15.60 in n = 7, and then 14.66:

```profile
60.52 0.66 DVE L1469 TENSOR_TENSOR delta<-bank,bo 128x512 f32<-128x512 f32 x1
...
76.12 0.66 DVE L1469 TENSOR_TENSOR delta<-bank,bo 128x512 f32<-128x512 f32 x1
...
90.78 0.68 DVE L1469 TENSOR_TENSOR delta<-bank,bo 128x512 f32<-128x512 f32 x1
```

  TensorE's round 7 took 13.08, because VectorE may fall behind: its bias-add started 0.5 us after the end of the projection at 60.05, and 3.0 after the one at 73.13. Also the parts in the prediction's list add up to 17.2, not to the 16.7 that it used, and in n = 9 and 10 the 2.0 for the next batch don't arise.
- *n = 4 and 5, 10.4*: the sum of TensorE's pieces counted each by its whole duration, which overlaps the start of the next; 9.29 is their length from start to start.
- *Start*: pv(0) at 31.19, forecast 31.2. The number is right by parts that cancel: the last of the first loads let TensorE start at 14.66 (forecast 14), the first two value groups took 5.4 us, at clocks of 0.50 and 0.70, and not 4, and the steps behind them took less than forecast.
- *Drain*: 39.2 us from pv(7) to the slots, forecast 39.6. Right in this profile, and its parts along VectorE are within 0.6 us each; the other two profiles of this kernel have 37.2 and 37.3.
- *"Full rounds are nearly bound by PE"* was wrong for the kernel before, as b_few_slots shows; it is true only for the kernel after, together with VectorE.
- *Rival A*, the clock stays up, with 0.14: in three profiles of the unedited kernel it did in 18 of the 21 rounds 4 to 10, and fell in rounds 7 and 10 of one and in round 10 of another. In the first profile it held in all of them. Its price was too small as well: 2.3 for rounds 8 to 10, where these took 8.2 less than forecast, and one fall makes a round 3.6 to 4.3 longer.
- *Rival B*, latency: what it names is real and was priced far too low. With the distance taken back the time is 634, not 623.5.
- *"The 4.5 us store wait is inside this"*: inside, but worth 10.5 in the faster kernel.
- *"Cost nothing"* for GpSimd and ScalarE, and nothing for the loops and the weight loads: right as far as runs show. VectorE waited for rstd_d once, 1.0 us in an early round, and the round loops written out left the time as it was.
- The 1.2 us held back for unseen waits were not needed.

What each part is worth can't be added up: without the distance all 36 us go, without four banks 15, with the old stores 10.5. No run took back the new order of VectorE and GpSimd, or the move of the keys and values, so their share stays open.

Open: what brings the clock down. It fell behind pauses, it fell among slot matmuls without a pause, and in round 7 it fell in one of three profiles of the same program. Open too is whether the joined slots have a share in a_slots_joined, and whether the waits bring about the falls in a_two_banks.

## What to carry to other kernels

A busy engine isn't a bound: ask of each piece of work whether it stands where the engine would else wait, and whether taking it out would move anything. When steps of one item stand in one round of a pipeline, the round costs the latency of their chain; spread over rounds it costs the work of the busiest engine, and that work has to be counted from start to start at full clock. An engine that may fall behind for one round does not set the length of that round, only the mean over several. And a transfer that stood in a slow kernel's way for 4.5 us stands in a faster one's for 10.

## What the hardware showed that I had not expected

- One fall of the clock makes a round of the changed kernel 3.6 to 4.3 us longer (16.71 at a mean of 0.80 beside 13.14 at 1.00), but the fall in round 10 of a_third moved the last slots by 1.9 only. In the kernel before, rounds at 0.77 and 0.87 took 18.93 and 18.30: where latency sets the round, the clock moves it less.
- Less work made no gain: with 2.7 us of matmuls left out, in the one profile taken, the clock fell in a round that kept it in three profiles of the unedited kernel, and the round took 18.05 instead of 15.40. Whether the missing matmuls brought that about is not shown.
- A store that had to land behind the same loads landed at the same time in both kernels: VectorE's waits for it end at 68.9 and 68.7 us, after 4.5 and 10.1 us.
- The same program ran 594.95 to 606.03 in 16 runs, at mean clocks of 0.869 to 0.901.
